# A transformer block on one NeuronCore: the split of two projections moves from the preparation to the first attention batch, and four places are reordered

## The chip, the cores and the metric

The kernel runs on one core of one Trainium2 chip, as one program in one launch. The metric is the device time in microseconds (us) from the start to the end of that program. The engines of the core are named as in the profile: PE (TensorE, matrix products and transposes; PEld is its weight load), DVE (VectorE), ACT (ScalarE), POOL (GpSimd) and SP (SyncE, which here only issues transfers). Sixteen DMA engines move data between HBM and the on-chip memories.

## The reference, cut to what matters

Eight batches of 512 rows with 256 features pass through one attention layer with 16 heads of 16 features, and then through a mixture of 8 experts of which each row uses 2.

```python
mod = (silu(c) @ wmod).reshape(8, 6, 1, 256)      # shift, scale and gate, for attention and for experts
h = layernorm(x) * (1 + ca) + sa
qkv = h @ W_qkv + b_qkv
scores = einsum('bihd,bjhd->bhij', q, k) / 4 + rel_bias[clip(i - j + 256, 0, 512)]
x = x + ga * (softmax(scores) @ v @ W_out + b_out)
h = layernorm(x) * (1 + cb) + sb
out = sum over the 2 chosen experts e of weight_e * (gelu(h @ w_up[e].T) @ w_down[e].T)
x = x + gb * (layernorm(out) + h)
```

All is float32. The kernel keeps float32 accuracy in the score product by splitting q and k into three bfloat16 parts each and stacking six products of parts in one matmul of 96 rows.

## The kernel before, in words

The program has four blocks, one after another, with a barrier of all engines between them: `prepare`, `attention`, `route`, `experts`. The change touches the first two.

**prepare** (lines 135 to 491). For each batch b, DVE takes moments of the rows (`moments`), POOL raises the variance to the power -0.5 (`deviations`), DVE forms the offset (`offsets`), ACT normalises four tiles (`normal`), PE transposes them (`turn`), and DVE and ACT each apply scale and shift to one half (`modulate`). Batch 0 stays on the chip as `h1`; batches 1 to 7 go through a pair of buffers `ht` to HBM (`store_h` on POOL, array `h1t`), so `modulate(b)` first waits until the store of batch b-2 has landed (`h_out`). For batch 0 the block also projects q and k in two halves each. The four halves are numbered k = 0 to 3 (q0, k0, q1, k1); ACT writes each into one of two slots of `qf`, DVE splits it into three bfloat16 parts (`split`), SP stores the parts to HBM (`store_parts`, array `splits`) and reads them back in stacked form with twelve transfers per pair (`load_stack`, into `qs` and `ks`: k = 0 and 1 feed heads 0 to 7, k = 2 and 3 feed heads 8 to 15). The two slots of parts are freed by `parts_out`. SP also loads rows of the bias table into `s_tile`, four heads at a time (`Ahead.load`, groups 0 and 1 here, 2 and 3 in `attention`). At its end SP stores the modulation rows (`mod_rows`), waits for that to land, and POOL waits for its last stores.

**attention** (lines 500 to 1201). A loop over 8 batches and, in each, 16 heads n. For a head, PE multiplies scores for four tiles t, DVE adds the bias and keeps the minimum (`add_bias`), POOL subtracts it for tiles 0 and 1 and ACT for tiles 2 and 3 (both called `lower`), PE transposes the result of the head before (`turn_scores`), ACT takes the exponential in two halves (`exp`), and PE weighs v of the head before that (`weigh`). Each engine runs its own hand-written order. Between these steps stands other work at fixed places written as n or n + 0.5: on PE the uses of one shared accumulator `ps_m` (table `USES`: projections for the next batch, transposes and output products of the batch before), on ACT and DVE the reading out of it (`read_shared`, `between`), and on POOL the function `beside`: the splits for the next batch (`split_high`, `split_low`), half of the residual and the split of expert weights (`piece_high`, `piece_low`, four per batch), the deviation and the rest (`deviation`, `rest_of`), the copy of v (`move_v`) and the load of the next `h1` (`load_h1`). SP issues the transfers in the order of its function `batch`. A batch is called first (b = 0), middle or last (b = 7); the first has no work of a batch before it.

**route** and **experts** are not touched by the change.

## Time and profile before

| | before |
|---|---|
| median of 3 runs | 1292.79 us (1292.64 to 1295.68) |
| profiled execution, its own time | 1292.79 us |
| its span in the profile | 1291.0 us |
| preparation | 0 to 75.19 us |
| attention | 75.19 to about 740 us |
| experts | about 780 to 1291 us |
| PE busy | 1098.4 us, 85% |
| POOL busy | 858.3 us, 66% |
| DVE busy | 785.0 us, 61% |
| ACT busy | 641.2 us, 50% |

A row of the timeline gives start and length of an instruction, its engine, line, operation and tiles; square brackets say how long the engine idled before it and what ended that. Shares of busy time are averages over stages with different limits, so each stage is read for itself. The three runs and the profiled execution agree within 0.3%.

### The profile page before, as it was taken

What the parts mean: (1) busy time and instruction counts of PE and PEld (TensorE: products, weight loads), DVE (VectorE), ACT (ScalarE), POOL (GpSimd) and SP (SyncE); (2) the same over time, 40 slices, a digit from 0 to 9 for tenths busy, and PEclk for the clock granted to TensorE, in tenths of its full rate; (3) what the DMA queues carried; (4) which work ended last, traced back from release to release, by engine and by line L of the source; (5) the groups of instructions that cost most, each with busy time, mean ns of one, the idle gap of its engine ahead of it and who ended that gap; (6) DMA issues with size and microseconds to landing.
All of it is one profiled execution on the core that took longest, in us unless ns stands there. A gap on an engine that the chain in (4) does not pass through costs nothing. (4 is left out here: it accounts for less than half of the span.)

```text
span 1291.0 us, 30710 instructions
## 1 busy us (share of the span) xinstructions
PE 1098.4 (85%) x11290; PEld 879.2 (68%) x11291; DVE 785.0 (61%) x2056; ACT 641.2 (50%) x913; POOL 858.3 (66%) x951
## 2 busy tenths in 40 slices
PE   5469999999999999999999503999999999999900
PEld 3237777777777777777777402888888888888800
DVE  4536667567685676856768276554555555455567
ACT  3438777776767767677677202222222222222222
POOL 2347588685976868768666428566666666767656
PEclk9779999999999999999999855999999999999955
DMA  8976753855548555485350380134424344342364
GB/s 293 275 207 188 206 166 77 205 140 112 168 100 204 134 110 162 114 196 136 90 161 11 114 299 24 39 81 83 110 45 110 48 111 114 74 85 45 45 162 134
DMA packets 122892, 167.14 MB, mean 129 GB/s; under 512 B 13048, under 2 KB 99320, under 8 KB 122784
## 3 DMA queue, kind: packets, MB, share of 16 engines
q1 hardware_dynamic: 103200, 137.59, 38.6%
q0 software_dynamic: 19584, 28.11, 11.9%
q8 instruction: 68, 1.11, 0.4%
q14 instruction: 40, 0.33, 0.1%
HBM read 105.22 MB, written 60.44 MB: 128 GB/s over the span
## 5 line engine op out<-in xcount | busy, mean ns | idle before, releaser
L932 DVE CUSTOM_DVE_ANT_0 b_sn<-b_ps_s,s_tile 128x512 f32<-128x512 f32 x512 | 341.3, 688 | 191.7 <-PE b_ps_s L1061 188.6
L874 ACT ACTIVATE b_pt<-b_ps_t 128x1024 f32<-128x1024 f32 x256 | 259.5, 1018 | 73.3 <-PE b_ps_t L1075 73.3
L1075 PE MATMUL b_ps_t<-s_ident,b_sn 128*128 128x128 f32 x2048 | 267.7, 273 | 3.0 <-POOL b_sn L774 1.2
L1075 PEld LDWEIGHTS b_ps_t<-s_ident,b_sn 128*128 128x128 f32 x2048 | 236.6, 141 | 40.7 <-issue 10.4
L1661 ACT ACTIVATE d_g<-d_ps_u 128x512 f32<-128x512 f32 x156 | 92.8, 598 | 314.9 <-PE d_ps_u L1774 308.3
L774 POOL TENSOR_SCALAR b_sn<-b_sn,b_mn 128x512 f32<-128x512 f32 x256 | 175.2, 695 | 101.2 <-DVE b_mn L932 100.8
L866 ACT ACTIVATE b_sn<-b_sn,b_mn 128x512 f32<-128x512 f32 x256 | 182.0, 722 | 92.4 <-DVE b_mn L932 85.4
L1061 PE MATMUL b_ps_s<-s_ks,s_qs 96*128 96x512 bf16 x512 | 179.1, 386 | 28.1 <-PEq L144 18.0
L1774 PE MATMUL d_ps_u<-d_xp,k_wu 128*128 128x256 bf16 x1776 | 201.8, 274 | 0.0
L1789 PE MATMUL d_ps_y<-k_wd,d_gp 128*128 128x256 bf16 x1776 | 199.9, 273 | 0.0
L1774 PEld LDWEIGHTS d_ps_u<-d_xp,k_wu 128*128 128x128 bf16 x1776 | 173.7, 98 | 21.6
L1789 PEld LDWEIGHTS d_ps_y<-k_wd,d_gp 128*128 128x128 bf16 x1776 | 173.7, 98 | 20.1
L1613 POOL DMA_INDIRECT sums<-d_yo,d_places x78 | 131.9, 1690 | 59.5 <-issue 26.2
L1089 PE MATMUL b_ps_o<-b_pt,s_v 128*32 128x128 f32 x4096 | 138.3, 276 | 0.1
L1089 PEld LDWEIGHTS b_ps_o<-b_pt,s_v 128*32 128x32 f32 x4096 | 104.0, 109 | 40.8 <-ACT b_pt L874 36.5
L1699 DVE CAST d_xp<-d_ps_x 128x512 bf16<-128x512 f32 x39 | 27.0, 692 | 167.4 <-PE d_ps_x L1761 163.5
L1713 DVE TENSOR_TENSOR d_gp<-d_g,d_gp 128x512 bf16<-128x512 f32 x156 | 108.6, 696 | 5.4
L1590 POOL DMA_INDIRECT d_xg<-h_rows,d_tokens x80 | 80.8, 1010 | 45.8 <-POOL d_tokens L1586 33.2
L1602 POOL DMA_INDIRECT d_gates<-gate_rows,d_places x78 | 76.4, 980 | 43.1 <-POOL d_places L1598 30.7
L1711 DVE CAST d_gp<-d_g 128x512 bf16<-128x512 f32 x156 | 67.5, 433 | 36.3 <-ACT d_g L1661 32.2
L1061 PEld LDWEIGHTS b_ps_s<-s_ks,s_qs 96*128 96x128 bf16 x512 | 43.7, 98 | 60.8 <-DVE b_mn L932 36.1
L727 POOL TENSOR_TENSOR b_w_split<-b_w_raw,b_w_split 128x1024 bf16<-128x1024 f32 x32 | 68.8, 2150 | 0.0
(199 smaller groups left out, 1191.5 us busy)
## 6 DMA issues: line engine op xcount, KB each, us to landing
w_parts<-b_w_split SPq DMA_DIRECT2D x32, 512.0 KB, 3.6
splits<-s_parts SPq DMA_DIRECT2D x32, 384.0 KB, 2.9
s_qs<-splits SPq DMA_DIRECT2D x96, 128.0 KB, 5.9
s_ks<-splits SPq DMA_DIRECT2D x96, 128.0 KB, 7.4
b_w_raw<-in_w_up_t SPq DMA_DIRECT2D x16, 512.0 KB, 10.8
b_w_raw<-in_w_down_t SPq DMA_DIRECT2D x16, 512.0 KB, 7.1
k_wu<-w_parts SPq DMA_DIRECT2D x8, 1024.0 KB
k_wd<-w_parts SPq DMA_DIRECT2D x8, 1024.0 KB
```

The lines of the kernel that those rows point to most:

```text
L774: pool.tensor_scalar(sn[:, n % 2, t, :], sn[:, n % 2, t, :], -1.0, mn[:, n % 2, t:t + 1], ALU.mult, ALU.add).then_inc(lower_pool, 1)
L866: act.activation(sn[:, n % 2, t, :], sn[:, n % 2, t, :], ACT.Identity, bias=mn[:, n % 2, t:t + 1], scale=-1.0).then_inc(lower_act, 1)
L874: act.activation(pt[:, m, 2 * pair:2 * pair + 2, :], ps_t[:, 2 * pair:2 * pair + 2, :], ACT.Exp).then_inc(exped, 1)
L932: dve.tensor_tensor_reduce(sn[:, n % 2, t, :], ps_s[:, t % 2, :], ahead.tile[:, n, at:at + S], -1.0, BIG, ALU.add, ALU.min, mn[:, n % 2, t ...
L1061: pe.matmul(ps_s[:, t % 2, :], qs[:, half, m, t * P:(t + 1) * P], ks[:, half, m, :], start=True, stop=True).then_inc(scored, 1)
L1075: mm = pe.transpose(ps_t[:, j, t * P:(t + 1) * P], sn[:, m, t, j * P:(j + 1) * P], ident[:, :])
L1089: mm = pe.matmul(ps_o[2 * DK * t:2 * DK * (t + 1), n % TB * P:(n % TB + 1) * P], v[:, j, n, :], pt[:, n % 2, j, t * P:(t + 1) * P], start= ...
L1613: pool.indirect_dma_start(sums, bass.IndirectOffsetOnAxis(ap=places[:, u, 0, i:i + 1], axis=0), yo[:, u, i, :], None, compute_op=ALU.add). ...
L1661: act.activation(g[:, j, :], ps_u[:, j, :], ACT.Gelu).then_inc(gelued, 1)
L1713: dve.tensor_tensor(gp[:, u, 1, at], g[:, j, :], gp[:, u, 0, at], ALU.subtract).then_inc(g_split, 1)
L1774: mm = pe.matmul(ps_u[:, j // 2, j % 2 * ROWS:(j % 2 + 1) * ROWS], kept.wu[:, slot, w, c, j * P:(j + 1) * P], xp[:, u, x, c * ROWS:(c + 1) ...
L1789: mm = pe.matmul(ps_y[:, i, 0:D], gp[:, u, x, j * ROWS + i * P:j * ROWS + (i + 1) * P], kept.wd[:, slot, w, j, :], start=(j == 0 and n == ...
```

## The change

The split of k = 2 and 3 of batch 0 leaves `prepare` (DVE) and goes to POOL in the first attention batch; their stores and the twelve stacked loads follow it, behind the loads of the bias table. In `prepare` ACT's loop no longer runs one batch ahead: `modulate(b)` stands directly behind `normal(b)`; POOL stores a batch before it works out the next deviation. The load of `h1` for batch 1 is issued at the start of attention, and for the later ones at head 0 instead of head 14 of the batch before. The zeroing of `sums` (nine transfers of 4.25 MB in all) goes behind the last store of pieces of the first batch. In `beside` several steps change place, and ACT takes the second exponential before it reads the shared accumulator at n + 0.5.

```diff
@@ prepare, SP
             ahead.load(sp, ext_rows, 1)
-            for k in range(2, 4):
-                ahead.store_parts(sp, splits, 0, k, k + 1)
-            ahead.load_stack(sp, splits, 0, 1)
             sp.wait_ge(rows_done, 1)
@@ prepare, POOL
-            for b in range(4):
+            for b in range(3):
                 deviations(b)
             for b in range(1, B):
                 store_h(b)
-                if b + 3 < B:
-                    deviations(b + 3)
                 if b == 3:
...
-                    pool.wait_ge(h_out[1], 16)
-                    pool.dma_start(ahead.h1[:, :, :], h1t[1, :, :, :]).then_inc(ahead.h1_in, 16)
+                if b + 2 < B:
+                    deviations(b + 2)
@@ prepare, ACT
+            modulate(1)
             normal(2)
-            modulate(1)
             for k in range(2, 4):
                 project_out(k)
+            modulate(2)
             for b in range(3, B):
                 normal(b)
-                modulate(b - 1)
+                modulate(b)
                 if b in MOD_AFTER:
                     copy_rows(MOD_AFTER.index(b))
-            modulate(B - 1)
@@ prepare, DVE
             split(0)
+            split(1)
+            modulate(1)
             offsets(2)
             moments(3)
-            split(1)
-            modulate(1)
             offsets(3)
-            moments(4)
             for j in range(2):
                 values(j)
             modulate(2)
...
+            for b in range(3, B):
+                if b + 1 < B:
+                    moments(b + 1)
+                modulate(b)
+                if b + 1 < B:
+                    offsets(b + 1)
@@ attention, SP, first batch
                     for group in range(2, GROUPS):
                         ahead.load(sp, ext_rows, group)
+                    for k in range(2, 4):
+                        ahead.store_parts(sp, splits, 0, k, k + 1)
+                    ahead.load_stack(sp, splits, 0, 1)
...
-                if kind == "first":
-                    zero_sums()
...
                 store_pieces(b, 1)
+                if kind == "first":
+                    zero_sums()
@@ attention, POOL
+            load_h1(1, 0)
...
+                if first and n == 0:
+                    split_high(2, 2, 0)
+                if first and n == 0.5:
+                    split_low(2, 2)
+                if first and n == 1:
+                    split_high(3, 3, 0)
+                if first and n == 1.5:
+                    split_low(3, 3)
...
-                if n == 14 and b + 2 < B:
-                    load_h1(b + 2, use(b, kind, "v1") + 1)
+                if n == 0 and kind == "middle":
+                    load_h1(b + 1, uses_before(b, kind) - 1)
@@ attention, ACT
                         lower(b, n, t)
-                    read_shared(b, n + 0.5, kind)
                     if kind != "first" or n > 0:
                         exp(h - 1, (n + 1) % 2, 1)
+                    read_shared(b, n + 0.5, kind)
```

The steps of `beside` on POOL stand in this order now; first for the heads 12 to 15 of a middle batch before. L774 is `lower`, L721 `piece_high`, L727 `piece_low`, L687 the load of `h1`, L753 and L757 `rest_of`, L694 `move_v`.

```order
L765 TENSOR_SCALAR b_rstd<-b_mv 128x4
L767 TENSOR_TENSOR b_rstd<-b_rstd,b_power 128x4
L721 CAST b_w_split<-b_w_raw 128x1024
L774 TENSOR_SCALAR b_sn<-b_sn,b_mn 128x512 x2
L721 CAST b_w_split<-b_w_raw 128x1024
L774 TENSOR_SCALAR b_sn<-b_sn,b_mn 128x512 x2
L727 TENSOR_TENSOR b_w_split<-b_w_raw,b_w_split 128x1024
L687 DMA s_h<-h1t 128x1024
L753 TENSOR_TENSOR s_rest<-b_xb,b_mod 128x512
L757 TENSOR_TENSOR b_gated<-b_gated,s_rest 128x512
L774 TENSOR_SCALAR b_sn<-b_sn,b_mn 128x512 x2
L727 TENSOR_TENSOR b_w_split<-b_w_raw,b_w_split 128x1024
```

The same place on POOL in the changed kernel, where `lower` is L760, the pieces L707 and L713, the split of k1 L696 and L698, the rest L739 and L743.

```order
L753 TENSOR_TENSOR b_rstd<-b_rstd,b_power 128x4
L696 CAST s_parts<-s_rest 128x512
L698 TENSOR_TENSOR s_parts<-s_rest,s_parts 128x512
L707 CAST b_w_split<-b_w_raw 128x1024
L760 TENSOR_SCALAR b_sn<-b_sn,b_mn 128x512 x2
L713 TENSOR_TENSOR b_w_split<-b_w_raw,b_w_split 128x1024
L707 CAST b_w_split<-b_w_raw 128x1024
L760 TENSOR_SCALAR b_sn<-b_sn,b_mn 128x512 x2
L713 TENSOR_TENSOR b_w_split<-b_w_raw,b_w_split 128x1024
L739 TENSOR_TENSOR s_rest<-b_xb,b_mod 128x512
L743 TENSOR_TENSOR b_gated<-b_gated,s_rest 128x512
L760 TENSOR_SCALAR b_sn<-b_sn,b_mn 128x512 x2
```

The first `piece_low` moved from behind head 13 to between heads 12 and 13, the second from behind head 14 to directly behind head 13, and the second half of a split now precedes the first `piece_high`.

On ACT, heads 14 and 15 of a middle batch before: L879 reads `ps_m` into `b_ont`, L874 is `exp`, L866 `lower`.

```order
L879 ACTIVATE b_ont<-b_ps_m 128x512
L874 ACTIVATE b_pt<-b_ps_t 128x1024
L866 ACTIVATE b_sn<-b_sn,b_mn 128x512 x2
L879 ACTIVATE b_ont<-b_ps_m 128x512
L874 ACTIVATE b_pt<-b_ps_t 128x1024 x2
```

The same on ACT in the changed kernel, where L874 reads `ps_m` into `b_ont`, L869 is `exp` and L861 `lower`.

```order
L874 ACTIVATE b_ont<-b_ps_m 128x512
L869 ACTIVATE b_pt<-b_ps_t 128x1024
L861 ACTIVATE b_sn<-b_sn,b_mn 128x512 x2
L869 ACTIVATE b_pt<-b_ps_t 128x1024
L874 ACTIVATE b_ont<-b_ps_m 128x512
```

One exponential moved ahead of the second read of `ps_m` into `b_ont`.

## Rows read from the trace of the kernel before

**Rows 1.** The page: its head line.
```profile
span 1291.0 us, 30710 instructions
```
**Rows 2.** Busy time by stretch: stretch, length, five engines, PEclk, DMA share, GB/s.
```profile
0.00:75.19 75.19, 33.97 (x124) 20.97 (x125) 35.28 (x115) 27.82 (x49) 20.70 (x37) 0.82 0.95 264
244.89:326.67 81.78, 79.95 (x929) 61.46 (x929) 55.90 (x157) 60.08 (x77) 62.06 (x71) 1.00 0.56 142
```
**Rows 3.** Timeline of PE, middle batch, heads 14 and 15: start, length, instruction, idle before.
```profile
301.44 0.39 PE L1061 MATMUL b_ps_s<-s_ks,s_qs 96*128 96x512 bf16 x1 [0.94 <-DVE b_mn L932]
307.44 0.63 PE L1114 MATMUL b_ps_m<-s_ident,b_ot 128*128 128x128 f32 x4 [0.34 <-ACT b_ont L879]
```
**Rows 4.** Timeline of the SP queue, end of preparation.
```profile
67.29 0.38 SPq L223 DMA_DIRECT2D mod_rows<-a_rows  x1
```
**Rows 5.** Timeline of DVE, end of preparation.
```profile
60.15 0.81 DVE L342 TENSOR_SCALAR a_ht<-a_ps_t,a_scale,a_shift 128x512 f32<-128x512 f32 x1 [2.31 <-DMA h1t<-a_ht]
63.04 0.75 DVE L426 SCALAR_TENSOR_TENSOR a_rows<-a_rows,a_sgn 8x256 f32<-8x256 f32 x2
```
**Rows 6.** Timeline of ACT and PE, preparation.
```profile
37.52 2.06 ACT L280 ACTIVATE a_xt<-a_xt,a_less,a_rstd 128x256 f32<-128x256 f32 x4
45.17 1.97 PE L439 MATMUL a_ps_t<-s_ident,a_xt 128*128 128x128 f32 x8 [2.64 <-ACT a_xt L280]
47.07 2.48 PE L464 MATMUL a_ps_mod<-a_wm,a_silu 128*8 128x512 f32 x4
```
**Rows 7.** The store of a batch issued at 40.77 us (L251).
```profile
DMA to landing us min/median/max: 11.4/11.4/11.4
```
**Rows 8.** Stretches of transfers, columns as in rows 2: stacked loads, then table loads.
```profile
66.00:74.00 8.00, 0.00 (x0) 0.00 (x0) 0.00 (x0) 0.00 (x0) 0.00 (x0) 0.50 1.06 130
75.00:90.00 15.00, 13.05 (x52) 6.78 (x52) 7.25 (x21) 7.10 (x9) 7.76 (x12) 0.75 0.85 315
```
**Rows 9.** The last three of the eight table loads (L134), issued at 77.6 to 78.6 us.
```profile
DMA to landing us min/median/max: 7.1/8.0/8.7
```
**Rows 10.** Timeline of POOL, first attention batch, heads 2 and 4.
```profile
83.77 0.61 POOL L702 CAST s_parts<-s_qf 128x512 bf16<-128x512 f32 x1 [1.90 <-ACT s_qf L122]
84.46 1.16 POOL L704 TENSOR_TENSOR s_rest<-s_qf,s_parts 128x512 f32<-128x512 f32 x1
86.74 1.44 POOL L774 TENSOR_SCALAR b_sn<-b_sn,b_mn 128x512 f32<-128x512 f32 x2 [1.12 <-DVE b_mn L932]
98.07 1.04 POOL L721 CAST b_w_split<-b_w_raw 128x1024 bf16<-128x1024 f32 x1
```
**Rows 11.** Timeline of PE, first batch: transposes of heads 2 and 5.
```profile
91.65 1.04 PE L1075 MATMUL b_ps_t<-s_ident,b_sn 128*128 128x128 f32 x8
103.50 1.04 PE L1075 MATMUL b_ps_t<-s_ident,b_sn 128*128 128x128 f32 x8
```
**Rows 12.** The eight zeroing stores of 512 KB (L617).
```profile
DMA to landing us min/median/max: 8.1/10.5/12.8
```
**Rows 13.** The six loads of h1 in attention (L687).
```profile
DMA to landing us min/median/max: 3.8/3.9/4.1
```
**Rows 14.** Timeline of ACT, middle batch, head 14.
```profile
306.70 0.60 ACT L879 ACTIVATE b_ont<-b_ps_m 128x512 f32<-128x512 f32 x1
307.19 1.02 ACT L874 ACTIVATE b_pt<-b_ps_t 128x1024 f32<-128x1024 f32 x1
```
**Rows 15.** Timeline of DVE and POOL, middle batch, behind head 13.
```profile
297.95 2.83 DVE L994 SCALAR_TENSOR_TENSOR b_xb<-b_xb,b_rstd,b_mod 128x256 f32<-128x256 f32 x2
297.96 2.14 POOL L727 TENSOR_TENSOR b_w_split<-b_w_raw,b_w_split 128x1024 bf16<-128x1024 f32 x1
```
**Rows 16.** The same place in the last batch.
```profile
700.22 1.47 DVE L994 SCALAR_TENSOR_TENSOR b_xb<-b_xb,b_rstd,b_mod 128x256 f32<-128x256 f32 x2
699.89 1.52 POOL L774 TENSOR_SCALAR b_sn<-b_sn,b_mn 128x512 f32<-128x512 f32 x2 [1.49 <-DVE b_mn L932]
701.39 2.30 POOL L727 TENSOR_TENSOR b_w_split<-b_w_raw,b_w_split 128x1024 bf16<-128x1024 f32 x1
```

More of the change, by code:

```diff
@@ L345, in split @@
             def split(k):
-                out, rest = ahead.parts[:, k % 2, :, :], ahead.rest
+                out, rest = ahead.parts[:, k, :, :], ahead.rest
                 dve.wait_ge(qk_out, k + 1)
-                if k > 1:
-                    dve.wait_ge(ahead.parts_out[k % 2], 16)
-                dve.tensor_copy(out[:, 0, :], ahead.qf[:, k % 2, :]).then_inc(ahead.split_step, 1)
+                dve.tensor_copy(out[:, 0, :], ahead.qf[:, k, :]).then_inc(ahead.split_step, 1)
                 dve.wait_ge(ahead.split_step, k * 3 + 1)
-                dve.tensor_tensor(rest[:, :], ahead.qf[:, k % 2, :], out[:, 0, :], ALU.subtract).then_inc(ahead.split_step, 1)
+                dve.tensor_tensor(rest[:, :], ahead.qf[:, k, :], out[:, 0, :], ALU.subtract).then_inc(ahead.split_step, 1)
                 dve.wait_ge(ahead.split_step, k * 3 + 2)
@@ L825, in beside @@
                 if n == 12.5:
+                    piece_low(b, 2)
+                if n == 13:
                     piece_high(b, 3)
                 if n == 13.5:
-                    piece_low(b, 2)
+                    piece_low(b, 3)
                 if n == 14 and not first:
                     rest_of(b - 1, 0)
-                if n == 14.5:
-                    piece_low(b, 3)
-                if n == 15 and not first:
+                if n == 14.5 and not first:
                     rest_of(b - 1, 1)
-                if n == 15.5 and not last:
+                if n == 15 and not last:
                     move_v(b + 1, 0, use(b, kind, "v1") + 1)
```

24 lines of the change are left out of this document (5 added, 19 removed).

## The prediction

> **What bounds the kernel now.** I read the page first, for the span of 1291.0 us [rows 1]; the program's own time for the same execution is 1292.79 us, which is also the median of the runs, so 1.8 us lie around the span and no correction is needed between the sum and the median. Then the busy time by stretch. In the preparation (75.19 us) no engine is busy for half of the time, and the DMA engines are at 0.95 [rows 2]. In a middle attention batch (81.78 us) PE is busy for 79.95 us at full clock: PE sets the pace, and what adds to the time is whatever makes PE wait. The first batch has no such idle time: from head 2 to head 5 its transposes stand 11.85 us apart, 3.95 us for each head [rows 11]. Then the timeline of PE in a middle batch, for the waits: 0.94 us at head 14 for DVE, 0.34 us at head 15 for ACT's read of the shared accumulator [rows 3]. The last two blocks are not touched. The change has to be read in three places: the preparation, the first batch, and heads 11 to 16 of the seven later batches.
>
> **The preparation: -1.0 us, between -4.6 and +1.** Removed at its end are two stores of 384 KB, twelve stacked loads and one load of h1, 2.8 MB. The store of the modulation rows is issued at 67.29 us behind the stacked loads, and the block ends at 75.19 [rows 4, 2]. In the new order this store waits for DVE alone. But ACT's loop now goes through normal, PE's turn and modulate of one batch before it starts the next, and POOL stores a batch before it computes a deviation. I replayed the block from 26 us on, where the orders part. The store of batch 2 leaves POOL at about 38.2 us, some five us after the stacked loads of k = 0 and 1 begin; the store of 40.77 us in the same position took 11.4 us to land [rows 7]. So modulate(4) is released at 49.6. Behind it stand its own 0.8 [rows 5] and a row copy of 0.6, so normal(5) starts at 51.0; one loop with 2.1 for normal, 2.0 for turn, 2.5 for the modulation product and 0.6 for the copy makes 7.2 (58.2) [rows 6]; the next, without product and copy but with modulate and offset, 5.1 (63.3); the last one 4.9 (68.2). The steps on the rows take 3.0 (the last one starts 2.9 after modulate [rows 5]); store and landing of 48 KB, which no row shows without a queue, I put at 2.6, the barrier at 0.4: 74.2, against 75.19. If modulate(4) does not wait for that store, all lies 3.6 us earlier (-4.6); if the landing takes 2 us more, it is +1.
> The Trainium skill, page DMA: Bandwidth & Descriptors, section Queues, rings and completion order, says that each DMA engine takes turns packet by packet between its queues; by that POOL's store would not wait until SP's queue has drained, and the term would be -4.6. The 11.4 us speak against it for a store in the middle of stacked loads [rows 7].
>
> **The first batch: +6.0 us, between +3 and +10.** T is the start of attention. POOL splits q1 and k1 at heads 0 and 1; that is 1.9 us per half split (0.61 and 1.16 with their gaps) [rows 10], and lies beside PE's slow start. The path is through SP. It waits for h1 (3.9 us [rows 13]), then issues eight table loads; they landed at T + 12.1 before (78.6 + 8.7 [rows 9]) and land 4.2 later now, at T + 16.3. The store of q1's parts stands behind them in the same queue: 0.39 MB at 315 GB/s [rows 8] makes T + 17.5. At head 2 POOL's first split for the next batch needs that slot of parts, and `lower` of head 2 is queued behind it: 1.9 for the half split and 1.4 for two tiles [rows 10], T + 20.8. PE began the transposes of head 2 at T + 16.5 [rows 11]; they lose about 4. Next, SP loads the expert weights behind the stacked loads, which now start at T + 18.7 and move 1.57 MB at 130 GB/s [rows 8], 12.1 us; the first piece lands at T + 32.5. `piece_high` of head 5 waits for it, and `lower` of head 5 behind it: 1.04 and 0.7 [rows 10] make T + 34.3 against PE's T + 28.3 [rows 11]. The two lags are one chain, so the larger, 6.0, stays; later heads have slack on POOL. If the pieces came in time it would be 3 to 4, if the stack is slower, or PE's clock falls in the pause, 10.
>
> **Between first and second batch: +2 us, between 0 and +7.** The zeroing stores (8.1 to 12.8 us to land [rows 12]) now lie where h1 for batch 2 and x are wanted. h1 is issued about 5 us before its first product; 3.9 us alone [rows 13], 11.4 in a full queue [rows 7]; I take 2 late. In the middle batches h1 is issued at head 0 before the stacked loads, 8.6 us ahead of its product by the new order, so 3.9 is hidden and even 5.0 to 6.4 would be. That term is 0; if such a load took the 11.4 it would be 2.8 in each of six batches.
>
> **ACT's swap at head 14: +0.9 us in each of seven batches, +6.4.** In the second half of a head ACT has only one read of the shared accumulator, the second row transpose of head 14. ACT reaches it at 306.70, and PE, which needs the accumulator back for the next transposes, starts at 307.44 after 0.34 us of waiting [rows 14, 3]. With the exponential ahead (1.02 long [rows 14], 0.92 from start to start) the read ends 0.92 later, and PE waits 1.26. Nothing is gained in exchange: that exponential is not wanted by PE before head 15's second group. ACT cannot be earlier, as its `lower` before it hangs on the scores of the same head. Bounds: 0 and 7.
>
> **POOL's new order at heads 11 to 14: +5.8 us, between -8 and +17.** DVE's products with two on-chip operands stand still while POOL works: two of them took 2.83 us from 297.95, beside a `piece_low` of 2.14 from 297.96, so 0.35 each when free [rows 15]. In the last batch such a pair was let in between POOL's instructions, one at a time: 1.47 us, and POOL's 1.36 and 2.14 became 1.52 and 2.30 [rows 16]. This stall is PE's 0.94 at head 14. Now one `piece_low` lies on the first pair (head 12.5) and the other right behind head 13, on the second pair. Replayed with these durations and turns taken one by one, the first pair ends 0.7 to 1.5 later than before, and the second lets one product in and holds the other for 2.14: it ends 0.4 to 1.25 later than at 300.78. I take 0.8 in each of six batches and 1.0 in the last: 4.8 + 1.0. If both pairs slip in, the old 1.17 vanishes (-8); if the scores of head 13 are hit as well, it is 2.5 each.
>
> **Sum.** -1.0 + 6.0 + 2.0 + 6.4 + 5.8 = +19.2; 1292.8 + 19.2 = 1312 us.
>
> **Rivals.**
> (a) POOL's new order frees DVE. The pieces are over earlier (the second one at head 13.5 instead of 14.5), so heads 14 and 15 run freely. For it: the 0.94 us is due to exactly this overlap [rows 3, 15]. Against it: both pieces now lie on a pair. The last term becomes -8.2 instead of +5.8: 1298 us.
> (b) The moved bytes are the gain (the other side). Place: the preparation, full at 0.95 of DMA with 264 GB/s [rows 2]; 2.8 MB less are 10.6 us less. The first batch has DMA to spare, so it hides them. Then -10.6, and if the later batches cost 0.5 each, +3.5: 1285.7 us. It decides for faster as long as the seven batches cost less than 0.96 each, with 0.3% of 3.9 us left over. Against it: ACT's chain of 4.9 to 7.2 us per batch sets the end of the preparation, and POOL waits for the store behind the table loads.
> (c) h1 comes late in the middle batches too: 2.8 in six of them, +17: 1329 us. For it: it is now loaded one head ahead instead of three. Against it: the 3.9 us [rows 13].
> (d) The attention terms are covered, and only the start counts: -1.0 + 6.0 + 2.0, 1299.8 us. That is also what would be seen if ACT's and POOL's new orders do nothing. Against it: the wait of 0.34 shows that there is no slack in front of the swap.
>
> **How the numbers follow.** Forecast 0.50 (its own range 1302 to 1322), (a) 0.17, (b) 0.13, (c) 0.11, (d) 0.09. Three runs of this kernel spread by 0.24%, so about 0.3%, 3.9 us, can be told from no change. Below 1288.9 lies most of (b): 0.09. Within lie its rest and the low edge of (a): 0.08. The rest, 0.83, is slower. The range of 1294 to 1330 takes in the bounds of the start (10 below, 10 above with a swap at 0 or late pieces) and of POOL's order, and (a), (d) and the middle of (c); it leaves out (b).
>
> **What would show it.** The start of attention near 74 us (71 or less: the stores are not in the way). In the first batch POOL idle before its first cast of head 2 with DMA as the releaser, and a second wait for the weights at head 5; PE's transposes of head 5 34 us after the start. Wait of PE at head 15 for ACT of 1.2 instead of 0.34. DVE's pairs at heads 12.5 and 13 longer than 1 us both, and a wait of PE at head 14 of 1.5 to 2. A middle batch of 83.5 instead of 81.78. The forecast is wrong if a middle batch is not over 82, or if the attention starts before 70.

## The result

The changed kernel takes 1330.18 us (median of 4 runs, 1326.35 to 1332.06), the kernel before 1293.85 us (4 runs, 1292.64 to 1295.68): a ratio of 1.0272, 95% interval 1.0253 to 1.0291. It is slower by 36 us where 19 were forecast; the median lies 0.2 us past the end of the range. The profiled execution took 1329.79 us. One of the seven executions of run 3 below took 2950 us, the six others 1297 to 1301; it enters no ratio.

The page of the changed kernel, its head line and the granted clock in 40 slices, answers to [rows 1]:

```profile
span 1328.1 us, 30712 instructions
PEclk9779999999999999999999855799999999999965
```

The span is 37.1 us longer. The stretches (the columns of [rows 2]): the preparation, the first batch with the start of attention, and two middle batches.

```profile
0.00:71.19 71.19, 35.58 (x124) 20.68 (x125) 30.96 (x107) 28.14 (x49) 18.87 (x36) 0.86 0.77 239
71.19:170.94 99.75, 89.99 (x929) 63.18 (x929) 53.57 (x158) 65.38 (x82) 62.95 (x77) 0.93 0.78 203
170.94:255.35 84.41, 80.10 (x930) 61.37 (x929) 58.00 (x157) 60.02 (x77) 62.53 (x71) 1.00 0.62 154
255.35:341.21 85.86, 81.59 (x929) 62.73 (x928) 58.07 (x157) 60.35 (x77) 62.53 (x71) 0.98 0.56 134
```

The preparation is 4.0 us shorter with the DMA engines at 0.77 instead of 0.95. A middle batch takes 84.41 us at full clock (81.78 before) and 85.86 where the clock was not full throughout. DVE is busy for 2 us more in a middle batch (58.0 against 55.9) with the same 157 instructions: its products wait inside their own records, as the pairs below show.

**Where the 37 us are.** From the trace I took the start of PE's weighted sums (the product into `ps_o`) for all 128 heads; the difference between one and the next is an interval. Intervals are numbered from 0 in each batch: in number 0 PE transposes head 2, in 3 head 5, in 10, 11 and 12 it scores heads 13, 14 and 15, in 14 head 1 of the next batch. Against the same intervals of before:

| part | us |
|---|---|
| first weighted sum (preparation) | -3.9 |
| first batch: intervals 0, 3, 4 | +5.75, +4.1, +0.3 |
| boundary to the second batch: interval 14 | +1.6 |
| six middle batches | +2.6, +4.1, +3.9, +2.6, +4.2, +3.6 |
| last batch up to its last weighted sum | +3.9 |
| behind the last weighted sum, to the end of routing | +4.2 |
| expert block and the rest | +0.3 |

In a middle batch of +2.6 it is +0.58 in interval 10, +1.29 in 11 and +0.87 in 12, with -0.13 in 9; where a batch costs 4, interval 11 has +2.5 to +2.9.

**The first batch.** PE and POOL in the changed kernel: start, length, instruction, idle before and who ended it (PE's transposes answer to [rows 11], POOL's casts to [rows 10]).

```profile
91.75 0.41 PE L1070 MATMUL b_ps_t<-s_ident,b_sn 128*128 128x128 f32 x2 [3.86 <-POOL b_sn L760]
107.90 0.41 PE L1070 MATMUL b_ps_t<-s_ident,b_sn 128*128 128x128 f32 x2 [2.41 <-POOL b_sn L760]
109.64 1.91 PE L1070 MATMUL b_ps_t<-s_ident,b_sn 128*128 128x128 f32 x8
...
89.08 0.61 POOL L688 CAST s_parts<-s_qf 128x512 bf16<-128x512 f32 x1 [6.79 <-issue]
106.05 1.04 POOL L707 CAST b_w_split<-b_w_raw 128x1024 bf16<-128x1024 f32 x1 [4.80 <-DMA b_w_raw<-in_w_up_t]
```

POOL stands twice, 6.79 us ahead of the cast of head 2 and 4.80 us ahead of the cast of the piece at head 5, and PE behind it 3.86 and 2.41 us. The row of the first wait names no releaser (`issue`); the store of q1's parts, which frees the slot that this cast needs, was issued at 79.36 us and landed 9.6 us later, at 88.94, just ahead of the cast. After each pause PE's transposes run for a while at nearly half speed: 1.91 us for eight where they take 1.04 at full clock.

**Heads 12 to 15 of a middle batch** (answers to [rows 3, 15]; `L989` is the old `L994`, `L713` the old `L727`, `L874` the old `L879`):

```profile
313.62 0.39 PE L1056 MATMUL b_ps_s<-s_ks,s_qs 96*128 96x512 bf16 x1 [2.23 <-DVE b_mn L927]
315.49 1.91 PE L1070 MATMUL b_ps_t<-s_ident,b_sn 128*128 128x128 f32 x8
321.98 0.63 PE L1109 MATMUL b_ps_m<-s_ident,b_ot 128*128 128x128 f32 x4 [1.19 <-ACT b_ont L874]
...
305.92 2.31 DVE L989 SCALAR_TENSOR_TENSOR b_xb<-b_xb,b_rstd,b_mod 128x256 f32<-128x256 f32 x2
309.98 2.98 DVE L989 SCALAR_TENSOR_TENSOR b_xb<-b_xb,b_rstd,b_mod 128x256 f32<-128x256 f32 x2
...
304.46 2.31 POOL L713 TENSOR_TENSOR b_w_split<-b_w_raw,b_w_split 128x1024 bf16<-128x1024 f32 x1
310.38 2.29 POOL L713 TENSOR_TENSOR b_w_split<-b_w_raw,b_w_split 128x1024 bf16<-128x1024 f32 x1
```

Each of DVE's pairs now lies beside one of POOL's differences (2.31 and 2.98 us instead of 0.87 for a free pair and 2.83). PE's wait at head 14 is 2.23 us instead of 0.94, that at head 15, for ACT's read of the shared accumulator, 1.19 instead of 0.34.

### The profile page after: what moved, and what is told of

Read it like the earlier page. It is cut to its first block and busy times, and to the rows that moved or that the text cites. A ratio compares the mean times of both kernels' runs of the same rounds, so it can differ in the third digit from the quotient of the medians.

```text
span 1328.1 us, 30712 instructions
## 1 busy us (share of the span) xinstructions
PE 1115.8 (84%) x11290; PEld 889.4 (67%) x11291; DVE 795.6 (60%) x2048; ACT 643.0 (48%) x913; POOL 867.1 (65%) x959
## 5 line engine op out<-in xcount | busy, mean ns | idle before, releaser
L869 ACT ACTIVATE b_pt<-b_ps_t 128x1024 f32<-128x1024 f32 x256 | 259.5, 1017 | 89.1 <-PE b_ps_t L1070 89.1
L1070 PE MATMUL b_ps_t<-s_ident,b_sn 128*128 128x128 f32 x2048 | 274.3, 277 | 9.8 <-POOL b_sn L760 8.1
L1070 PEld LDWEIGHTS b_ps_t<-s_ident,b_sn 128*128 128x128 f32 x2048 | 243.3, 143 | 48.1 <-issue 19.0
L760 POOL TENSOR_SCALAR b_sn<-b_sn,b_mn 128x512 f32<-128x512 f32 x256 | 175.3, 696 | 116.5 <-DVE b_mn L927 115.5
L861 ACT ACTIVATE b_sn<-b_sn,b_mn 128x512 f32<-128x512 f32 x256 | 182.4, 721 | 101.1 <-DVE b_mn L927 94.1
L1056 PE MATMUL b_ps_s<-s_ks,s_qs 96*128 96x512 bf16 x512 | 181.9, 391 | 27.4 <-DVE b_mn L927 20.5
L713 POOL TENSOR_TENSOR b_w_split<-b_w_raw,b_w_split 128x1024 bf16<-128x1024 f32 x32 | 70.6, 2207 | 0.0
```

Of the source, the lines that this page charges most:

```text
L760: pool.tensor_scalar(sn[:, n % 2, t, :], sn[:, n % 2, t, :], -1.0, mn[:, n % 2, t:t + 1], ALU.mult, ALU.add).then_inc(lower_pool, 1)
L861: act.activation(sn[:, n % 2, t, :], sn[:, n % 2, t, :], ACT.Identity, bias=mn[:, n % 2, t:t + 1], scale=-1.0).then_inc(lower_act, 1)
L869: act.activation(pt[:, m, 2 * pair:2 * pair + 2, :], ps_t[:, 2 * pair:2 * pair + 2, :], ACT.Exp).then_inc(exped, 1)
L1056: pe.matmul(ps_s[:, t % 2, :], qs[:, half, m, t * P:(t + 1) * P], ks[:, half, m, :], start=True, stop=True).then_inc(scored, 1)
L1070: mm = pe.transpose(ps_t[:, j, t * P:(t + 1) * P], sn[:, m, t, j * P:(j + 1) * P], ident[:, :])
```

## The experiments

The theory was that four parts of the change cost, each by a wait of its own: the first batch (two waits of POOL), POOL's order (DVE's products held), ACT's swap, and the boundary; and that PE's clock adds to them after pauses. The rivals were that a part is harmless by itself, or that the parts only cost together. Each run below is one edit; the times are medians, each with its ratio to the kernel before, run on the same chip. Since single executions of the kernel before lie between 1287 and 1300 us, I read the parts from the traces. The table holds, for each profiled execution, the difference in us from the profile of before: for the start of the first weighted sum, then for each part behind it, and last for the end of routing, which is their sum.

| kernel | first sum | first batch | six middle | last | behind it | end of routing |
|---|---|---|---|---|---|---|
| changed kernel | -3.9 | +11.7 | +20.9 | +3.9 | +4.2 | +36.8 |
| 1, ACT's swap | -1.6 | 0 | +5.5 | +0.9 | +4.0 | +8.9 |
| 2, POOL's order | +0.6 | 0 | +18.5 | +3.0 | 0 | +22.0 |
| 3, preparation and first batch | -4.2 | +7.7 | 0 | +0.2 | +1.8 | +5.6 |
| 4, h1 and zeroing stores | -0.5 | +2.4 | +24.5 | 0 | +4.0 | +30.5 |
| 5, pieces only | -2.2 | 0 | +12.3 | +3.0 | +1.8 | +14.8 |
| 6, differences as casts | 0 | 0 | +3.8 | +0.8 | 0 | +4.6 |
| 7, stores first | 0 | 0 | -0.1 | +0.2 | +4.1 | +4.2 |
| 8, differences late | -1.8 | 0 | -0.2 | +4.9 | +2.2 | +5.1 |
| 9, differences and stores late | -2.3 | 0 | -8.3 | 0 | +1.4 | -9.3 |
| 10, both mended | -4.5 | +4.0 | -8.5 | +0.2 | +4.3 | -4.5 |
| 11, 4 with POOL's order | 0 | +2.4 | +18.7 | +3.0 | 0 | +24.1 |
| 12, pieces behind h1 | -1.8 | 0 | -8.5 | +0.2 | +0.2 | -9.8 |

### 1. ACT's swap alone

```diff
@@ before
-                    read_shared(b, n + 0.5, kind)
                     if kind != "first" or n > 0:
                         exp(h - 1, (n + 1) % 2, 1)
+                    read_shared(b, n + 0.5, kind)
```

> The kernel before with one part of the change: ScalarE does exp's second half ahead of its shared read in every half head. Theory (the swap delays b_ont, so PE waits at head 15): the interval of head 15 grows from 5.19 to 6.04 us as in the changed kernel, .85 x 7 batches, about 1299 (+6), and nothing else moves. Rival (the swap costs nothing by itself; head 15 is late in the changed kernel because VectorE is): within 0.3% of 1293, and the wait of .34 us before head 15 stays.

1302.42 us (ratio 1.0071, 1.0048 to 1.0094). Interval 12 is 0.87 to 0.92 longer in each of seven batches, 6.2 us in all, and no other one changes. PE at head 15:

```profile
307.67 0.63 PE L1114 MATMUL b_ps_m<-s_ident,b_ot 128*128 128x128 f32 x4 [1.22 <-ACT b_ont L879]
```

The theory stands in mechanism and in the size of the interval; the median is 10 us above the kernel before instead of 6. The profile's other 4.0 us lie behind the last weighted sum, where nothing was edited (see "The clock behind the last batch").

### 2 and 5. POOL's order, whole and in half

```diff
@@ before, run 2
-                if n == 9.5 and not last:
+                if n == 10 and not last:
                     split_high(2, (b + 1) * 4 + 2, use(b, kind, "q1") + 1)
...
@@ before, runs 2 and 5
-                if n == 12.5:
-                    piece_high(b, 3)
-                if n == 13.5:
-                    piece_low(b, 2)
-                if n == 14.5:
-                    piece_low(b, 3)
+                if n == 12.5:
+                    piece_low(b, 2)
+                if n == 13:
+                    piece_high(b, 3)
+                if n == 13.5:
+                    piece_low(b, 3)
...
-                if n == 15 and not first:
+                if n == 14.5 and not first:
                     rest_of(b - 1, 1)
-                if n == 15.5 and not last:
+                if n == 15 and not last:
                     move_v(b + 1, 0, use(b, kind, "v1") + 1)
```

> The kernel before with GpSimd's new order from head 9.5 on, in all batches, and nothing else. Theory (GpSimd's products beside VectorE's two-operand products hold these up until head 13 and 14 are late, and PE's clock then falls in some batches): heads 13 and 14 grow by .6 and 1.3 to 2.8 us in seven batches, +13 to +19, about 1306 to 1313. Rival 1 (my forecast's size for this term): +5.8, about 1299. Rival 2 (the order by itself is harmless, its cost in the changed kernel comes from meeting ScalarE's swap): within 0.3% of 1293.

> The kernel before with only the second part of GpSimd's new order, from head 12 on (cast and difference of the third piece, then of the fourth, then the two steps of the rest, then the move of v); the splits of heads 9.5 to 11 stay where they were. Theory A (VectorE's products of the residual stand beside the two differences of the pieces, L727, now both before head 14): interval of head 14 (eleventh after the turn of the batch) grows by 1.3 in the full clock and 2.9 where PE's clock falls, that of head 13 stays: +8 to +18, and all of the whole order's loss of 22 but 3.5. Theory B (the splits, which now end half a head later, carry the loss): +0 to +3.

The whole order gives 1314.53 us (ratio 1.0153, 1.0124 to 1.0183), its second half 1308.26 us (1.0137, 1.0108 to 1.0167). Run 2 lies a little above its theory (1306 to 1313), and both its rivals fall. In the middle batches of run 5 only interval 11 grows: by 1.2 us in three of them and by 2.9 in the other three. In run 2 interval 10 grows by 0.57 as well (0.44 net of the -0.13 in interval 9). So theory A of run 5 holds in kind: the second half carries 15.3 of the 21.5 us (12.3 + 3.0 of 18.5 + 3.0), and 2.6 of the remainder are the 0.44 in six middle batches; the last batch loses the same in both. The other 3.6 come with the clock, which falls in three middle batches of six in run 5 and in five of six in run 2, at 1.6 us each. In middle batches of the full clock the order costs 1.7, not the 0.8 that I had taken. DVE and POOL in run 5:

```profile
293.96 2.33 DVE L994 SCALAR_TENSOR_TENSOR b_xb<-b_xb,b_rstd,b_mod 128x256 f32<-128x256 f32 x2
298.03 2.97 DVE L994 SCALAR_TENSOR_TENSOR b_xb<-b_xb,b_rstd,b_mod 128x256 f32<-128x256 f32 x2
...
292.51 2.31 POOL L727 TENSOR_TENSOR b_w_split<-b_w_raw,b_w_split 128x1024 bf16<-128x1024 f32 x1
298.43 2.29 POOL L727 TENSOR_TENSOR b_w_split<-b_w_raw,b_w_split 128x1024 bf16<-128x1024 f32 x1
```

The first of the two pairs before, where nothing of POOL's held it (the second is in [rows 15]):

```profile
294.94 0.87 DVE L994 SCALAR_TENSOR_TENSOR b_xb<-b_xb,b_rstd,b_mod 128x256 f32<-128x256 f32 x2
```

The work of before stands 0.98 us later here. With that taken off, the first pair ends 1.5 us late, and the second starts 1.1 and ends 1.2 us late, although it is hardly longer than before (2.83). That is the 1.2 us of interval 11 at full clock. I had bounded this delay at 0.4 to 1.25 and taken 0.8, as if the second wait swallowed much of the first delay.

### 6. The differences as two casts

```diff
@@ run 2
-                pool.tensor_tensor(w_split[:, i, 1, :], w_raw[:, i, :], w_split[:, i, 0, :], ALU.subtract).then_inc(w_low, 1)
+                pool.tensor_copy(w_split[:, i, 1, :], w_raw[:, i, :]).then_inc(w_mid, 1)
+                pool.wait_ge(w_mid, b * 4 + n + 1)
+                pool.tensor_copy(w_split[:, i, 1, :], w_raw[:, i, :]).then_inc(w_low, 1)
```

> The kernel before with GpSimd's whole new order, and each difference of a piece (a product of two SBUF operands, 2.1 us) replaced by two casts of one operand (1.0 us each), so that GpSimd is busy just as long; the low half of the split weights is left wrong. Theory A (what holds VectorE's two-operand products is that GpSimd is in an instruction at all): the pairs of VectorE at heads 12.5 and 13 stay at 2.2 to 3 us and the time at about 1314. Theory B (it is GpSimd's second operand, which takes the port that VectorE's second operand needs): the pairs fall to .9 and the time to 1293 to 1300.

1296.56 us (ratio 1.0035, 1.0017 to 1.0054). By time this is theory B, by the trace it is neither:

```profile
296.05 2.31 DVE L996 SCALAR_TENSOR_TENSOR b_xb<-b_xb,b_rstd,b_mod 128x256 f32<-128x256 f32 x2
300.10 1.89 DVE L996 SCALAR_TENSOR_TENSOR b_xb<-b_xb,b_rstd,b_mod 128x256 f32<-128x256 f32 x2
...
295.87 1.04 POOL L729 CAST b_w_split<-b_w_raw 128x1024 bf16<-128x1024 f32 x1
296.85 1.23 POOL L721 CAST b_w_split<-b_w_raw 128x1024 bf16<-128x1024 f32 x1
300.50 1.22 POOL L727 CAST b_w_split<-b_w_raw 128x1024 bf16<-128x1024 f32 x1
301.78 1.12 POOL L729 CAST b_w_split<-b_w_raw 128x1024 bf16<-128x1024 f32 x1
302.66 0.39 PE L1063 MATMUL b_ps_s<-s_ks,s_qs 96*128 96x512 bf16 x1 [1.14 <-DVE b_mn L934]
```

DVE's pairs are not free beside POOL's one-operand casts either: 2.31 and 1.89 us, not 0.87. But the second pair waits for one cast alone (1.89 is 0.87 and 1.0), though a second cast follows: it is 1.1 us shorter than beside a difference, PE waits 1.14 instead of 2.23, and its clock holds in every batch. So what counts is that POOL is in one instruction, and for how long that one lasts; DVE gets in between two of them. The Trainium skill, page SBUF — State Buffer, section SBUF: two separate sides, says that the pair of ports which VectorE and GpSimd share is locked by whichever instruction starts first, for the whole of it, also between a VectorE operation with two SBUF inputs and a GpSimd operation that reads SBUF. The second pairs agree with it: 1.89 us beside casts of 1.0 to 1.2, 2.97 beside a difference of 2.3.

### 3. Preparation and first batch alone

The edits of the diff to the preparation, to SyncE's start of attention and to POOL's heads 0 to 1.5; the rest of attention as before.

```diff
@@ before
+                    for k in range(2, 4):
+                        ahead.store_parts(sp, splits, 0, k, k + 1)
+                    ahead.load_stack(sp, splits, 0, 1)
                 load_pieces(b, 0)
...
+            load_h1(1, 0)
...
+                if first and n == 0:
+                    split_high(2, 2, 0)
```

> The changed preparation and first batch (splits of the second half of q and k moved into attention on GpSimd, table loads ahead of their stores, the load of h1 of batch 1 at the start of attention), with the rest of attention as before. Theory: attention starts at 71.2 (-4.0), GpSimd's wait for the slot and for the piece of weights cost PE +10.1 in the first batch, all other batches keep 81.8: about +6, 1299. Rival (a slow preparation is not what delays the first batch: PE's clock in the first batch, which fell after each pause, carries the loss on into later batches and the tail): over 1302.

1299.70 us (ratio 1.0052, 1.0031 to 1.0073). The start is 4.2 us earlier, intervals 0, 3 and 4 lose 7.7, and all later batches stand as before: theory, with nothing carried on. Interval 0 costs 5.83 as in the changed kernel, but interval 3 only 1.65 (4.1 there): the piece of weights landed 1.3 us earlier, and PE, waiting 1.28 instead of 2.41, kept its clock.

### 4 and 11. h1 and the zeroing stores, without and with POOL's order

```diff
@@ before
-                if n == 14 and b + 2 < B:
-                    load_h1(b + 2, use(b, kind, "v1") + 1)
+                if n == 0 and kind == "middle":
+                    load_h1(b + 1, uses_before(b, kind) - 1)
...
-                if kind == "first":
-                    zero_sums()
                 if kind != "last":
                     for k in range(2, 4):
                         ahead.store_parts(sp, splits, b + 1, k, (b + 1) * 4 + k + 1)
                 store_pieces(b, 1)
+                if kind == "first":
+                    zero_sums()
```

> The kernel before with only the two moved DMA groups: h1 of the next batch loaded at head 0 of the middle batches rather than at head 14 of the batch before, and the zeroing stores behind the stores of the pieces. Theory: both are hidden but for the boundary of the first batch (PE's wait for h1, 1.4 to 2 us): 1293 to 1295. Rival: h1 is late in each middle batch, +1 to +2.4 us each: 1300 or more.

> The kernel of the fourth run (h1's load at head 0, zeroing stores behind the pieces) with GpSimd's new order from head 9.5 on. Theory (h1 was late in the fourth run because GpSimd issued it behind the move of v at 15.5, after SyncE's loads of the stack; with the move at 15 it is issued ahead of them): PE's waits for h1 are gone but for the first boundary, the losses are those of the order alone, last weigh at +22 to +25, 1314 to 1317, so that the two parts cost less together than the sum of their own (26.5 + 22). Rival (the two add up): 1335 or more.

Run 4: 1321.91 us (ratio 1.0204, 1.0171 to 1.0237). The theory falls, the rival holds: this is the dearest single part, and I had put it at nothing. PE waits for h1 at six turns of a batch, for 1.0 to 2.9 us each, and in the second one POOL waits 4.92 us for the modulation rows, whose load SyncE issues behind the zeroing stores (interval 2, +6.8). Run 4, the loads of h1 and the turn of a batch (POOL's and SyncE's DMA issues, PE's first product with h1):

```profile
232.02 2.16 POOL L727 TENSOR_TENSOR b_w_split<-b_w_raw,b_w_split 128x1024 bf16<-128x1024 f32 x1
...
238.16 0.61 POOL L694 COPY s_v<-s_v_next 128x512 f32<-128x512 f32 x1
238.72 0.65 POOL L687 DMA_DIRECT2D s_h<-h1t  x1
237.42 4.39 SPq L114 DMA_DIRECT2D s_qs<-splits  x6
246.68 3.55 PE L1106 MATMUL b_ps_m<-s_h,s_wqkv 128*128 128x512 f32 x4 [2.28 <-DMA s_h<-h1t]
177.67 0.72 POOL L735 TENSOR_TENSOR b_gab<-b_ga,s_b_o 128x256 f32<-128x256 f32 x1 [4.92 <-DMA b_mod<-mod_rows]
```

The changed kernel at the same turn:

```profile
235.49 0.62 POOL L680 COPY s_v<-s_v_next 128x512 f32<-128x512 f32 x1
237.39 0.65 POOL L673 DMA_DIRECT2D s_h<-h1t  x1
239.08 4.73 SPq L114 DMA_DIRECT2D s_qs<-splits  x6
245.90 1.88 PE L1101 MATMUL b_ps_m<-s_h,s_wqkv 128*128 128x512 f32 x4
```

The time from issue to landing of the loads of h1 from 200 us on (answers to [rows 13]), in run 4 and in the changed kernel:

```profile
DMA to landing us min/median/max: 6.5/7.7/8.4
```

```profile
DMA to landing us min/median/max: 3.9/4.4/5.0
```

In the changed kernel h1 is issued 1.7 us ahead of the stacked loads and lands in 4.4 (median); in run 4 it is issued 1.3 us behind the first of them and lands in 7.7, too late by 2.3 at the turn shown. Run 11 shows that POOL's order makes the difference: 1316.92 us (ratio 1.0179, 1.0141 to 1.0216), its last weighted sum at +24.1, which is run 2's +22.0 and one wait of 2.17 us for h1 at the first boundary. In its middle batches h1 is issued 0.8 to 1.1 us ahead of the stacked loads, so 2.1 to 2.4 us earlier than in run 4. The move of v at 15 instead of 15.5, which the theory of run 11 names, is not what does it: the load stands behind both the move and `lower` of head 15 in either order. What has left the stretch between heads 14 and 15 is the difference `L727`, 2.16 us long, now done a head earlier. No run moves it alone. The two parts together cost less than the one of them alone. My rival (c), 2.8 us in each of six middle batches, is in kind what run 4 shows: 1.2 to 6.0 us at five turns of the middle batches, 17.5 in all, part of it the clock.

### 7. Stores first

```diff
@@ run 3 to run 7
-                    sp.wait_ge(h1_in, 16)
-                    for group in range(2, GROUPS):
-                        ahead.load(sp, ext_rows, group)
+                    load_pieces(b, 0)
                     for k in range(2, 4):
                         ahead.store_parts(sp, splits, 0, k, k + 1)
                     ahead.load_stack(sp, splits, 0, 1)
+                    sp.wait_ge(h1_in, 16)
+                    for group in range(2, GROUPS):
+                        ahead.load(sp, ext_rows, group)
```

> The changed preparation and first batch, with the rest of attention as before (the kernel of the third run), but SyncE's order at the start of attention is mended: pieces of weights first, then the stores of the split second halves and the load of their stack, and the tables of heads 8 to 15 last. Theory (both stalls of the first batch are SyncE's order: the slot of the parts comes free only when stores issued behind two table loads land, and the pieces are issued behind both): the intervals 0, 3 and 4 fall back to 3.95, the gain of 4 us in the preparation stays, 1288 to 1290. Rival (the tables, now behind the rest, are late at head 8, or the parts' stores still land after GpSimd's turn): 1293 or more.

1296.25 us (ratio 1.0035, 1.0020 to 1.0051). Both stalls are gone, all intervals of the first batch are those of before; so both were SyncE's order. But the rival's number came out, for a reason that neither theory nor rival names. The pieces, issued beside h1, made it land in 5.6 us:

```profile
78.16 2.08 PE L1103 MATMUL b_ps_m<-s_h,s_wqkv 128*128 128x512 f32 x2 [1.60 <-DMA s_h<-h1t]
```

and PE reached the first weighted sum at the old time. Up to the last weighted sum nothing is lost or won (+0.1); the 4.1 us behind it make the rest (see "The clock behind the last batch").

### 8 and 9. The differences a head later

```diff
@@ before, runs 8 and 9
-                if n == 13.5:
-                    piece_low(b, 2)
                 if n == 14.5:
-                    piece_low(b, 3)
+                    piece_low(b, 2)
...
+                if n == 15.5:
+                    piece_low(b, 3)
@@ SyncE, run 9 alone
-                store_pieces(b, 1)
...
                 if kind != "first":
                     load_x(b - 1, uses_before(b, kind) - 1)
+                    store_pieces(b - 1, 1)
...
```

> The kernel before with the two differences of the pieces one head later on GpSimd (the third piece's from 13.5 to 14.5, the fourth's from 14.5 to 15.5), behind VectorE's last products of the residual. Theory (the .94 us that PE waits for VectorE before head 14 is VectorE's pair of 2.83 us beside GpSimd's difference of 2.14 us): the pair falls to .9, PE's wait goes, -.6 to -.9 in each of 7 batches, 1287 to 1289. Rival (VectorE is late at head 14 by the number of its own instructions there, or the rest's steps now delay it): within 0.3% of 1293.

> The kernel before with GpSimd's differences of the third and fourth piece a head later, as in the eighth run, and SyncE's stores of these pieces moved behind the stack, the rest and the loads of the residual's inputs of the next batch. Theory (in the eighth run the 1.4 us won at each head 14 was given back because the late stores of the pieces made the residual's modulation load land after GpSimd's turn at head 4): head 14 keeps its -1.4 x 7, the intervals 2 go back to 4.17 to 4.89, the last weigh comes 9 to 10 us earlier, 1282 to 1284, or up to 4 more where PE's clock falls early behind the last batch. Rival (the loads of the next batch are late whatever stands ahead of them, or the pieces of the next batch now wait for their slot): 1290 or more.

Run 8: 1298.67 us (ratio 1.0052, 1.0032 to 1.0073). The step that was tested holds: DVE's pair falls from 2.83 to 0.87, PE's wait is gone, and interval 11 is 1.4 us shorter in each of the six middle batches, more than the 0.94 of the wait. The last batch wins nothing, where seven times had been expected: its pair took 1.47 before [rows 16] and takes 1.47 here. But a new wait stands at head 4 of the next batch:

```profile
298.68 0.87 DVE L994 SCALAR_TENSOR_TENSOR b_xb<-b_xb,b_rstd,b_mod 128x256 f32<-128x256 f32 x2
...
251.68 0.73 POOL L735 TENSOR_TENSOR b_gab<-b_ga,s_b_o 128x256 f32<-128x256 f32 x1 [2.33 <-DMA b_mod<-mod_rows]
254.56 0.41 PE L1075 MATMUL b_ps_t<-s_ident,b_sn 128*128 128x128 f32 x2 [2.49 <-POOL b_sn L774]
```

The later stores of the pieces pushed everything behind them on SyncE: the modulation rows of this turn are issued at 239.86 us where they were at 238.30 before, though the work before them stands 3.2 us earlier. They took 11.7 us to land (8.9 before), but at other turns the kernel before has up to 11.6 as well, so the late issue counts and not the landing. Run 9 moves these stores behind the loads: the wait is gone, -1.4 us stay in each of the six middle batches, and the kernel takes 1283.73 us (ratio 0.9927, 0.9899 to 0.9956). A middle batch of run 9:

```profile
241.17:321.55 80.38, 79.71 (x930) 61.50 (x929) 54.04 (x157) 60.33 (x77) 62.05 (x71) 1.00 0.57 144
```

### 10 and 12. With the new preparation

Both have run 3's preparation, run 9's edits and the order below at SyncE's start of attention.

```diff
@@ run 10 to run 12
                     sp.wait_ge(h1_in, 16)
+                    load_pieces(b, 0)
                     for k in range(2, 4):
                         ahead.store_parts(sp, splits, 0, k, k + 1)
                     ahead.load_stack(sp, splits, 0, 1)
-                    load_pieces(b, 0)
                     for group in range(2, GROUPS):
                         ahead.load(sp, ext_rows, group)
```

> The changed preparation and first batch together with the two moves of the ninth run, and at the start of attention SyncE waits for h1 first, then stores the split second halves, loads their stack, then the pieces, and the tables of heads 8 to 15 last. Theory (the seventh run lost the 4 us of the preparation only because the pieces were issued beside the load of h1): first turn 4 us earlier than before, first batch as before, heads 14 -1.4 x 7: last weigh 13 to 14 us earlier, 1278 to 1280, or up to 4 more with the early fall of the clock. Rival (moving the stack's load up beside h1 and the parts delays the first batch in another place): 1284 or more.

> The kernel of the tenth run with SyncE's loads of the first two pieces moved up, directly behind its wait for h1 (so they neither run beside the load of h1, as in the seventh run, nor behind the stack, as in the tenth). Theory (the 4.0 us that interval 3 lost in the tenth run was GpSimd's wait for the pieces, 5.42 us): the interval falls back to 3.95, the start stays 4 us earlier, heads 14 keep -1.4 x 7, the last weigh comes 13 to 14 us earlier: 1279 to 1281, or up to 4 more with the early fall of the clock behind the last batch. Rival (the pieces, 1 MB beside the stores of the parts, make these land late and GpSimd waits for the slot of head 2): 1284 or more.

Run 10: 1288.86 us (ratio 0.9965, 0.9949 to 0.9981), the rival's number: behind the stack the pieces come too late, and interval 3 loses 4.0.

```profile
99.37 1.04 POOL L710 CAST b_w_split<-b_w_raw 128x1024 bf16<-128x1024 f32 x1 [5.42 <-DMA b_w_raw<-in_w_up_t]
```

Run 12: 1283.75 us (ratio 0.9916, 0.9899 to 0.9933). The first batch is that of before and the heads 14 of the six middle batches are 1.4 us shorter. But in this execution the start was only 1.8 us earlier: already the preparation ended late, with the store of the modulation rows issued at 70.71 us where the changed kernel has 68.70. So the intervals are as expected but for the last batch, the time misses the 1279 to 1281, and the run cannot be told from run 9. Both beat both kernels, by 0.7 to 0.8% the one before.

## Why the prediction was right or wrong

Faster, same or slower: right. Size: half, and even that is helped by a miss the other way, as the preparation won 2.9 us more than forecast. By its own steps:

- **Preparation, -1.0 forecast, -3.9 measured.** The step that failed is the landing of the store of batch 2. I took 11.4 us from [rows 7] as the price of a store in the middle of stacked loads; it landed in 7.6, and modulate(4) came 3.4 us earlier:

```profile
38.52 0.64 POOL L248 DMA_DIRECT2D h1t<-a_ht  x1 [5.43 <-ACT a_ht L282]
46.22 0.81 DVE L336 TENSOR_SCALAR a_ht<-a_ps_t,a_scale,a_shift 128x512 f32<-128x512 f32 x1 [3.18 <-DMA h1t<-a_ht]
```

  The Trainium skill, page DMA: Bandwidth & Descriptors, section Queues, rings and completion order, has each DMA engine take turns between its queues packet by packet. The result by that rule was -4.6, which I set aside on one row; the measurement is nearer to it, though 7.6 us is still far from h1's 3.9. One profile also was too little here: in nine executions with the old preparation the first weighted sum lies between 87.9 and 90.8 us (mean 89.3), in four with the new one (without run 7) between 85.7 and 88.4 (mean 86.6). The gain is 2.7 on the mean.
- **First batch, +6.0 forecast, +10.1 measured.** Both stalls came at the named instructions, the second with the DMA as releaser in its row, the first by the landing of the store. The transposes of head 5 stood 36.7 us after the start where I had 34: the piece landed 34.9 us after it, not 32.5. The rest, 1.7 us, is PE at the lower clock right after its pause, which I had named as a bound and put into no term.
- **First boundary, +2 forecast, +1.6 measured**, with the wait for h1 (1.39 us) as named.
- **h1 in the middle batches, 0 forecast, 0 measured.** The loads of h1 were issued 1.7 to 2.0 us ahead of the stacked loads and were in time, as forecast. Run 4 shows how near the edge it was, and that it hung on a part of POOL's order that the prediction did not connect with it. Rival (c) did not come about here for that reason.
- **ACT's swap, +6.4 forecast**, 6.1 in the changed kernel (about 0.87 in each of seven batches) and 6.2 alone; PE's wait of 1.26 came as 1.19.
- **POOL's order, +5.8 forecast, +18.7 measured** (the 24.8 of seven batches less 6.1). This is the main miss. The step on the pairs was right in kind; what failed is the size put on both together, 0.8 us a batch. At full clock a middle batch loses 1.7: the second pair ends 1.2 late, and head 13 is hit as well, which was named as a bound only (+10.4 in six). The last batch loses 3.0 instead of 1.0, with slower transposes there too. The rest, some 5 us, is the clock, which stood in no term here: PE's longer pause at head 14 is followed in four middle batches by transposes slower than at full clock (1.70 to 1.91 us for eight), which makes 1.2 to 1.6 more each time.
- **Behind the last batch, nothing forecast, +4.2 measured.**

Rival (a), a gain from POOL's order, fell with run 2; (b), the moved bytes as the gain, is right in its first half only: the preparation did become shorter; (d) fell with runs 1 and 2.

**The clock behind the last batch.** Behind the last weighted sum PE has little to do. The first output products there, in the changed kernel and in the one before:

```profile
756.01 3.78 PE L1122 MATMUL b_ps_m<-s_wo,b_ont 128*128 128x256 f32 x8 [0.69 <-ACT b_ont L874]
760.57 3.78 PE L1122 MATMUL b_ps_m<-s_wo,b_ont 128*128 128x256 f32 x8 [0.78 <-DVE b_gated L955]
```

```profile
722.97 1.99 PE L1127 MATMUL b_ps_m<-s_wo,b_ont 128*128 128x256 f32 x8 [0.69 <-ACT b_ont L879]
```

The same three stretches of the kernel before and then of run 7, whose last weighted sums stand 0.1 us apart (the third column from the right is PE's granted clock: 1.00 is 2.4 GHz, 0.50 is 1.2):

```profile
720.00:722.00 2.00, 1.03 (x7) 0.80 (x8) 0.23 (x1) 0.60 (x1) 0.41 (x1) 1.00 0.24 97
722.00:724.00 2.00, 1.31 (x8) 0.97 (x7) 0.00 (x0) 0.60 (x1) 1.92 (x3) 1.00 0.00 0
724.00:726.00 2.00, 1.22 (x6) 0.76 (x5) 0.69 (x1) 0.00 (x0) 1.05 (x2) 1.00 0.00 0
```

```profile
720.00:722.00 2.00, 0.96 (x6) 0.72 (x7) 0.30 (x1) 0.60 (x1) 0.34 (x1) 0.97 0.34 135
722.00:724.00 2.00, 1.31 (x6) 0.82 (x5) 0.00 (x0) 0.60 (x1) 1.92 (x3) 0.50 0.00 0
724.00:726.00 2.00, 2.00 (x6) 1.63 (x5) 0.00 (x0) 0.00 (x0) 0.95 (x1) 0.50 0.00 0
```

PE does the same work there, and yet the clock falls some 6 us behind the last weighted sum in run 7 and about 15 us behind it in the kernel before, at a cost of 4.1 us. Over the fourteen profiles this part costs 0 to 4.3 us. It hardly is the chance of single executions alone: all twelve of run 7 took 1294.7 us or more, where 21 of 27 of the kernel before on the same chip took less, and up to the last weighted sum the two profiles agree within 0.1 us. But it follows no single edit either: the three profiles with POOL's whole order and the old preparation (runs 2, 6, 11) show none of it, run 1 with ACT's swap alone shows 4.0, and the changed kernel, which has all of them, 4.2. So those 4.2 us cannot be put down to a part of the change. What decides stays open.

## What to carry to other kernels

Price a reordering on GpSimd by which VectorE products with two on-chip operands it will stand beside, and add the delays of successive pairs; what decided here is how long one GpSimd instruction lasts. Where DMAs move, write down the order of issue on every queue around the place: one GpSimd instruction of 2.2 us ahead of a load or not decided whether the load came ahead of twelve others, and moving a store helped only once the loads behind it had been moved too. Where the busiest engine gains a pause, look for what its clock does behind it, and read parts of a change from intervals in one trace rather than from times, which here spread by 12 us over single executions of one kernel.

## What was not expected of the hardware

- A pause of PE of 2.2 to 3.9 us inside full work was followed in some cases by a lower granted clock and in others not: with a wait of 2.2 us at head 14 it fell in four of the six middle batches of the changed kernel and in five of six in run 2, never with 1.14 us (run 6) or with 0.94 (before). One fall cost 1.2 to 1.7 us. In run 4 it fell behind waits of 2.18, 2.28 and 2.91 us, and not behind 0.99, 1.83 and 2.21. Which of equal pauses it follows was not found.
- VectorE's pairs beside GpSimd: 0.87 us free, 1.9 to 2.3 beside casts of 1.0 to 1.2 us with one operand, 2.3 to 3.0 beside differences of 2.1 to 2.3 us.
- The same 512 KB load of h1 landed (medians) in 3.9 us when issued 10 us ahead of the twelve stacked loads [rows 13] (6.1 in run 5, where the stores of two pieces ran beside it), in 4.4 when issued 1.7 to 2.0 us ahead of them, in 7.7 when issued 1.3 us behind the first of them.
